# A fused decoder layer: scores taken two batches behind, last two batches handled singly, gate sums broadcast by TensorE

**Trace summary.** The page is one execution under the profiler, slowest core; times in us unless marked ns, Lnnn a source line. Parts: engine busy times, 40 slices in busy tenths (PEclk is TensorE's granted clock), DMA queues, the critical chain, the costliest instruction groups (busy, mean ns, idle before and its releaser), DMA issues. The chain is left out here.

```text
span 255.2 us, 6255 instructions
## 1 busy us (share of the span) xinstructions
PE 197.6 (77%) x2279; PEld 135.3 (53%) x2279; DVE 157.1 (62%) x383; ACT 122.8 (48%) x333; POOL 130.3 (51%) x246
## 2 busy tenths in 40 slices
PE   3899176899998999799889789969978987705511
PEld 2874022247476556666576556756755856604401
DVE  7399999764555344257854845675684564677340
ACT  1142355444355265276436656735855857304312
POOL 8979600656502592155792534366185274393341
PEclk9999869899999999799985999989999999555555
DMA  6660000000000200200020030040030030020000
GB/s 182 147 185 1 3 0 1 1 0 3 3 0 3 85 0 3 85 0 4 3 85 3 0 105 3 0 106 1 6 100 6 3 103 23 2 85 0 21 21 21
DMA packets 11454, 8.94 MB, mean 35 GB/s; under 512 B 2745, under 2 KB 10401, under 8 KB 11425
## 3 DMA queue, kind: packets, MB, share of 16 engines
q1 hardware_dynamic: 10432, 8.51, 11.2%
q10 hardware_dynamic: 992, 0.04, 0.2%
HBM read 7.47 MB, written 1.08 MB: 34 GB/s over the span
## 5 line engine op out<-in xcount | busy, mean ns | idle before, releaser
L1005 DVE TENSOR_REDUCE nm<-score 128x8 f32<-128x1024 f32 x32 | 39.0, 1222 | 24.1 <-PE score L604 24.0
L501 ACT ACTIVATE u<-score 128x1024 f32<-128x1024 f32 x32 | 32.6, 1018 | 27.7 <-PE score L616 27.7
L604 PE MATMUL score<-km,qf 32*128 32x512 f32 x128 | 36.2, 662 | 5.0 <-ACT u L501 3.0
L610 PE MATMUL score<-qm,kf 32*128 32x512 f32 x128 | 37.0, 652 | 0.0
L813 PE MATMUL bankPV<-u,vz 128*32 128x128 f32 x512 | 18.6, 290 | 6.5 <-ACT u L501 6.5
L286 POOL TENSOR_SCALAR qm<-qf,mcol 128x512 f32<-128x512 f32 x16 | 11.7, 749 | 23.0 <-DVE qf L993 16.9
L616 PEld LDWEIGHTS score<-nmT,sel 32*128 32x128 bf16 x256 | 10.9, 95 | 18.0 <-issue 18.0
L863 PE MATMUL bankY<-ctm,xt 128*128 128x33 f32 x128 | 18.4, 303 | 2.0 <-ACT y1s L515 0.6
L813 PEld LDWEIGHTS bankPV<-u,vz 128*32 128x32 f32 x512 | 14.0, 114 | 10.4 <-ACT u L501 8.6
L863 PEld LDWEIGHTS bankY<-ctm,xt 128*128 128x128 f32 x128 | 17.6, 220 | 3.2 <-DVE xt L1070 2.0
L813 PE MATMUL bankPV<-u,ez 128*32 128x128 f32 x512 | 18.7, 291 | 0.0
(11 more groups left out here) (236 smaller groups left out, 470.5 us busy)
## 6 DMA issues: line engine op xcount, KB each, us to landing
u<-gates_out SPq DMA_DIRECT2D x8, 512.0 KB, 4.0
xt<-in_x_dram SPq DMA_DIRECT2D x4, 256.0 KB, 3.8
cin<-in_ctx_dram SPq DMA_DIRECT2D x4, 256.0 KB, 4.7
out_dram<-abT SPq DMA_DIRECT2D x8, 128.0 KB, 2.6
xTr<-in_L_attn_convk_w_dram SPq DMA_DIRECT2D x1, 192.0 KB, 3.1
xTr<-in_L_attn_convq_w_dram SPq DMA_DIRECT2D x1, 192.0 KB, 3.4
pk<-in_L_attn_kproj_w_dram SPq DMA_DIRECT2D x1, 128.0 KB, 2.2
pq<-in_L_attn_qproj_w_dram SPq DMA_DIRECT2D x1, 128.0 KB, 3.1
```

The source lines that it names most:

```text
L501: nc.scalar.activation(prob[:, i % 2, k:k + 2, :].rearrange("p k s -> p (k s)"), sc[:, 512 * k:512 * (k + 2)], ACT.Exp, scale=SQ_SCALE).th ...
L604: ins = mm(sc[:, 512 * k:512 * (k + 1)], qf[r, n, :], km[r, n % (2 * CB)].rearrange("p j s -> p (j s)"), start=True, stop=True)
L610: mm(sc[:, 512 * k:512 * (k + 1)], kf[r, n, :], qm[r, n % (2 * CB)].rearrange("p j s -> p (j s)"), start=True, stop=False)
L1005: nc.vector.tensor_reduce(nm[:, i % 2, J * k:J * (k + 2)], sc[:, 512 * k:512 * (k + 2)].rearrange("p (h s) -> p h s", s=S), AX_X, ALU.max, ...
```

**Old kernel.**

| what | value |
|---|---|
| median of 3 runs | 257.17 us (253.48 to 258.87) |
| profiled execution | 257.06 us, span 255.2 us |
| PE busy | 197.6 us, 77% of the span |
| DVE busy | 157.1 us, 62% |
| POOL busy | 130.3 us, 51% |
| ACT busy | 122.8 us, 48% |
| mean granted TensorE clock | 0.88 |
| DMA | 8.94 MB, mean 35 GB/s |

**Computes.**

```python
x = layernorm(x + attention(x))      # 16 heads of 8; Q and K from a 3-tap conv of projections,
                                     # scores * tau + delta, tau and delta = sigmoid(conv(gelu(depthwise conv(x))))
x = layernorm(x + mlstm(x, ctx))     # 4 heads of 32: C = (q k^T / sqrt(32)) * exp(log_D - max log_D),
                                     # log_D from a running sum of log_sigmoid(forget gate) plus input gate,
                                     # divided by max(|row sum|, exp(-max)), then a norm per head
x = layernorm(x + ffn(x))            # 128 -> 128 with inputs and weights quantised in blocks of 32
```

**Modification.**

- The transposed scores run two batches behind the plain ones instead of one (three buffers for the maximum instead of two), so that batches 0 and 1 start with a step aa and the last two end with a step bb.
- The work behind pv goes in nine groups instead of eight pairs: seven pairs, then batch 14 and batch 15 singly. For these two the scanned gates do not travel through DRAM: a step ld writes the causal mask to PSUM and adds, with a one-hot row as weight, the gate sums of each head on all partitions; ScalarE exponentiates from PSUM with the other gate as bias.
- Q and the convolution heads of all chunks are placed ahead of or at the start of the loop; the order lists of all engines are new, the zero fills of vz and ez come after the first taps, and an unused diagonal build (diag) is dropped.
- GpSimd's three steps on the way to quantisation (the scale and the sum of z2, and zc) become one on GpSimd before the norm (hl) and two on VectorE (z2, and the subtraction in qa). Buffers are shared or ringed differently (y1s has five instead of three).

```diff
+GR = ((0, 2), (2, 2), (4, 2), (6, 2), (8, 2), (10, 2), (12, 2), (14, 1), (15, 1))
+NG = len(GR)
+GROUP_OF = {b0 + v: (p, v) for p, (b0, nb) in enumerate(GR) for v in range(nb)}
+
+BY_ROWS = (7, 8)
+
...
-TAU_BANK = ("S2", "S3", "PV", "PV")
-CONV_CHUNKS = ()
-CONV_BANK = ()
+TAU_BANK = ("S2", "P", "P", "P")
...
 PE_ORDER = """
-    tx.0 ab.0 hw.0 mT.0 mT.1 tx.1 wT.0 tx.2 wT.1 tx.3 K.0 del.0 K.1 Q.0 del.1 tau.0 del.2 tau.1 del.3 tau.2 v1.0 v2.0 tau.3 nmT.0 gw.0 Q.1 v1.1 edT.0 V.0
...
+    tx.0 ab.0 hw.0 mT.0 mT.1 tx.1 tau.0 wT.0 tx.2 del.0 wT.1 cT.0 K.0 K.1 tx.3 Q.0 tau.1 gw.0 aa.0 del.1 cg.0 Q.1 aa.1 nmT.0 tau.2 ow.0 del.2 tau.3 rc.0
+    v1.2 nmT.1 del.3 Q.2 edT.0 v1.3 Q.3 v2.2 V.0 edT.1 v2.3 edT.2 K.2 nmT.2 pv.0 nmT.3 v1.4 edT.3 V.1 pv.1 v1.5 cm.0 y1.0 v2.4 yT.0 cT.1 v2.5 nmT.4 cT.2
+    pv.2 v1.6 V.2 nmT.5 pv.3 v1.7 V.3 y1.1 v2.6 yT.1 K.3 nmT.6 v2.7 gF.0 cm.1 pv.4 v1.8 nmT.7 cm.2 pv.5 v1.9 gF.1 y1.2 qk.0 MT.0 V.4 v2.8 yT.2 hst.0 gF.2
...
+    ffn.2 gF.5 cm.6 v2.15 nmT.14 pv.12 MT.5 qk.4 cm.7 pv.13 nmT.15 hst.4 cm.8 qk.5 y1.6 dT.3 bb.14 yT.6 hst.5 bb.15 ffn.3 gF.6 pv.14 dT.4 qk.6 MT.6 y1.7
+    pv.15 yT.7 ffn.4 gF.7 y1.8 dT.5 ld.7 yT.8 hst.6 gF.8 ffn.5 qk.7 MT.7 ld.8 MT.8 hst.7 qk.8 hst.8 dT.6 ffn.6 dT.7 ffn.7 dT.8 ffn.8
 """
...
-    ident.0 zeros.0 consts.0 tapD.0 tapT.0 tapD.1 tapT.1 tapD.2 tapT.2 tapD.3 tapT.3 tapD.4 tapT.4 tapD.5 tapT.5 tapD.6 tapT.6 tapD.7 tapT.7 km.0 qm.0
...
+    ident.0 consts.0 tapD.0 tapT.0 tapD.1 tapT.1 zeros.0 tapD.2 tapT.2 tapD.3 tapT.3 tapD.4 tapT.4 tapD.5 tapT.5 km.0 km.1 qm.0 tapD.6 tapT.6 split.0
...
-                elif name == "z2":
-                    pool.wait_ge(hc_done, i + 1)
-                    pool.wait_ge(x1_done, i + 1)
+                elif name == "hl":
+                    nb = GR[i][1]
+                    pool.wait_ge(hs_done, i + 1)
                     if i == 0:
                         pool.wait_ge(fb_done, 1)
                     if i >= 2:
-                        pool.wait_ge(bn_done, i - 1)
-                    hf = hc[:, i % 2].rearrange("p b h d -> p b (h d)")
-                    link(nc.gpsimd.tensor_tensor(hf, hf, rows[:, 0, :].unsqueeze(1).to_broadcast([P, 2, D]), ALU.mult))
-                    nc.gpsimd.tensor_tensor(z2[:, i % 2], hf, x1[:, i % 2], ALU.add).then_inc(z2_done, 1)
-                elif name == "zc":
-                    pool.wait_ge(bn_done, i + 1)
-                    if i >= 2:
-                        pool.wait_ge(zb_done, i - 1)
-                        pool.wait_ge(qa_done, i - 1)
-                    for v in range(2):
-                        ins = nc.gpsimd.tensor_scalar(z2c[:, i % 2, v, :], z2[:, i % 2, v, :], mv[:, i % 2, v, 0:1], 1.0,
-                                                      ALU.subtract, ALU.mult)
-                    ins.then_inc(zc_done, 1)
+                        pool.wait_ge(z2_done, i - 1)
+                    nc.gpsimd.tensor_tensor(hsl[:, i % 2, 0:NH * nb].rearrange("p (h v) d -> p h v d", v=nb),
+                                            hs[:, i % 2, 0:NH * nb].rearrange("p (h v) d -> p h v d", v=nb)[:, :, :, 0:DH],
+                                            rows[:, 0, :].rearrange("p (h d) -> p h d", h=NH).unsqueeze(2).to_broadcast([P, NH, nb, DH]),
+                                            ALU.mult).then_inc(hl_done, 1)
...
+                elif name == "dec" and i not in BY_ROWS:
+                    w = NH * GR[i][1]
+                    act.wait_ge(dm_done, i + 1)
+                    t = dec[:, i % 2, 0:w * S]
+                    nc.scalar.activation(t, t, ACT.Exp).then_inc(dec_done, 1)
                 elif name == "dec":
-                    act.wait_ge(dm_done, i + 1)
-                    t = dec[:, i % 2].rearrange("p h s -> p (h s)")
-                    nc.scalar.activation(t, t, ACT.Exp).then_inc(dec_done, 1)
+                    act.wait_ge(ld_ps, BY_ROWS.index(i) + 1)
+                    act.wait_ge(g_done, i + 1)
+                    if i >= 2:
+                        act.wait_ge(cc_done, i - 1)
+                    for h in range(NH):
+                        ins = nc.scalar.activation(dec[:, i % 2, S * h:S * (h + 1)], pb[:, S * h:S * (h + 1)], ACT.Exp, bias=g[:, i % 2, h:h + 1])
+                    ins.then_inc(dec_done, 1)
...
+                elif name == "aa":
+                    free("S0", "S1", "S2", "S3")
+                    if i == 0:
+                        pe.wait_ge(km_done, 1)
+                        pe.wait_ge(q_sb, 1)
+                    score_a(i, (0, 1), aX)
+                    score_a(i, (2, 3), aY)
+                    held["S0"] = held["S1"] = (mX, i + 1)
+                    held["S2"] = held["S3"] = (mY, i + 1)
                 elif name == "v1":
-                    if i < B:
-                        free("S0", "S1")
-                        if i % CB == 0:
-                            pe.wait_ge(km_done, i // CB + 1)
-                            pe.wait_ge(q_sb, i // CB + 1)
-                        score_a(i, (0, 1), aX)
-                        held["S0"] = held["S1"] = (mX, i + 1)
-                    if i > 0:
-                        free("S2", "S3")
-                        if (i - 1) % CB == 0:
-                            pe.wait_ge(qm_done, (i - 1) // CB + 1)
-                        if i == 1:
-                            pe.wait_ge(consts, 1)
-                        score_b(i - 1, (2, 3))
-                        pe.wait_ge(nmT_sb, i)
-                        less_max(i - 1, (2, 3), bY)
-                        held["S2"] = held["S3"] = (eY, i)
+                    free("S0", "S1")
+                    if i % CB == 0:
+                        pe.wait_ge(km_done, i // CB + 1)
+                        pe.wait_ge(q_sb, i // CB + 1)
+                    score_a(i, (0, 1), aX)
+                    held["S0"] = held["S1"] = (mX, i + 1)
+                    free("S2", "S3")
+                    if i % CB == 2:
+                        pe.wait_ge(qm_done, i // CB + 1)
+                    if i == 2:
+                        pe.wait_ge(consts, 2)
+                    score_b(i - 2, (2, 3))
+                    pe.wait_ge(nmT_sb, i - 1)
+                    less_max(i - 2, (2, 3), bY)
+                    held["S2"] = held["S3"] = (eY, i - 1)
                 elif name == "v2":
-                    if i < B:
-                        free("S2", "S3")
-                        score_a(i, (2, 3), aY)
-                        held["S2"] = held["S3"] = (mY, i + 1)
-                    if i > 0:
-                        free("S0", "S1")
-                        score_b(i - 1, (0, 1))
-                        less_max(i - 1, (0, 1), bX)
-                        held["S0"] = held["S1"] = (eX, i)
+                    free("S2", "S3")
+                    score_a(i, (2, 3), aY)
+                    held["S2"] = held["S3"] = (mY, i + 1)
+                    free("S0", "S1")
+                    score_b(i - 2, (0, 1))
+                    less_max(i - 2, (0, 1), bX)
+                    held["S0"] = held["S1"] = (eX, i - 1)
+                elif name == "bb":
+                    free("S0", "S1", "S2", "S3")
+                    score_b(i, (0, 1, 2, 3))
+                    pe.wait_ge(nmT_sb, i + 1)
+                    less_max(i, (2, 3), bY)
+                    less_max(i, (0, 1), bX)
+                    held["S2"] = held["S3"] = (eY, i + 1)
+                    held["S0"] = held["S1"] = (eX, i + 1)
...
+                elif name == "ld":
+                    free("P")
+                    mm(pb[:], identb[:], maskb[:].unsqueeze(1).to_broadcast([P, NH, S]), start=True, stop=False)
+                    pe.wait_ge(nG_done, i + 1)
+                    for h in range(NH):
+                        ins = mm(pb[:, S * h:S * (h + 1)], ident[0:NH, h:h + 1].to_broadcast([NH, P]), nG[0:NH, i % 2, :], start=False, stop=(h == NH - 1))
+                    ins.then_inc(ld_ps, 1)
+                    held["P"] = (dec_done, i + 1)
...
+                elif name == "z2":
+                    nb = GR[i][1]
+                    w = NH * nb
                     dve.wait_ge(rh_done, i + 1)
-                    if i >= 2:
-                        dve.wait_ge(z2_done, i - 1)
-                    nc.vector.tensor_tensor(hc[:, i % 2].rearrange("p v h d -> p h v d"),
-                                            hs[:, i % 2].rearrange("p (h v) d -> p h v d", v=2)[:, :, :, 0:DH],
-                                            hn8[:, 5, :].rearrange("p (h v) -> p h v", v=2).unsqueeze(3).to_broadcast([P, NH, 2, DH]),
-                                            ALU.mult).then_inc(hc_done, 1)
+                    dve.wait_ge(hl_done, i + 1)
+                    link(nc.vector.tensor_tensor(hc[:, i % 2, 0:nb].rearrange("p v h d -> p h v d"),
+                                                 hsl[:, i % 2, 0:w].rearrange("p (h v) d -> p h v d", v=nb),
+                                                 hn8[:, 5, 0:w].rearrange("p (h v) -> p h v", v=nb).unsqueeze(3).to_broadcast([P, NH, nb, DH]),
```

(91 more changed lines are left out.)

483 lines of the change are left out of this document (248 added, 235 removed).

**Estimate beforehand.** The prediction took TensorE to set the pace in the loop and one pair's serial chain to set the end in the tail. Its sum: 257 - 10 (tail) - 5 (loop) - 2 (head) = 240 us, range 229 to 250.

**Outcome.** New time over old: 0.947, so faster.

The changed kernel takes 242.0 us (median of 4 runs) against 258.0 us for the kernel before (a fourth run, of 260.2 us, was added to its three): a ratio of 0.947, 95% interval 0.931 to 0.964. (Ratios leave disturbed executions out, medians do not.) The profiled execution took 241.9 us, with a span of 240.2 us, 15.0 us less than before.

What follows compares the result with a forecast made beforehand.

Steps and rivals of the forecast that it cites:

- -10 us predicted: Tail, from the end of the last score exponential to the end of the span: about 10 us shorter in sum.
- 7 us from the gap between the scan of the last gates and the decay exponential: Tail: a 10.6 us stretch, mostly DRAM trip and GpSimd mask work, gets a new path; about 7 us saved.
- 5 us from the stretch between the product hst and the end: Tail: 20.7 us for two batches; the last group has one, without three GpSimd steps ahead; 5 us less.
- 2 us for doubled small steps: Tail: batches 14 and 15 each pay small steps' fixed costs, and group 14 crosses 15 on VectorE; 2 us back.
- the estimate of 3 us for the new path: Tail, scan to decay exponential: a few small matmuls and four short exponentials replace the old path, estimated at 3 us.
- the way to a slower kernel: Tail: two full single-batch chains add 8 us, part of the case of about 262 us; slower had chance 0.05.
- predicted -5 us through shorter waits on exponentials: Loop: about half of TensorE's 11.3 us of waits on exponentials and the mLSTM product recovered, say 5 us.
- the longer distance lets the exponential end before its product comes up: Loop: with the longer distance a batch's exponential ends before its product with V; say 5 us recovered.
- predicted -2 us: Head: later zero fills and no diagonal build bring first taps forward, maxima stand between the last taps; about -2 us.
- the strongest way to a slower kernel: Head: first exponential waits about 8 us for last delta taps behind maxima and projections on VectorE; slower had chance 0.05.

**Why the prediction of 240 us came out: the saving at the end right, the lengths of the stages wrong.**

**Main cause of the outcome.** The kernel went from 258.0 to 242.0 us (ratio 0.947, 95% interval 0.931 to 0.964), and this gain hangs on the end of the kernel: batches 14 and 15 go through gates, mLSTM, norms, feed-forward and store singly, with their gate sums spread by one-hot matmuls instead of a trip through DRAM. With that end alone put back (a last pair, gates through DRAM) and everything else of the change kept, the kernel took 256.0 us, a ratio of 0.989 (0.975 to 1.004), and TensorE again waited 15.0 us for the quantised input of the feed-forward product, against 5.0 us in the changed kernel and 16.3 us before. With the single batches kept and only the DRAM trip back it took 248.3 us (0.966). So roughly 5 us come from the one-hot sums and 6 us from the single batches. The serial chain shows it as well: from the end of the last scan of the gates to the end of the span 34.1 us passed before, 32.0 us with the end put back, 28.9 us with only the DRAM trip back, and 23.3 us in the changed kernel. What the new end would bring by itself in the kernel before was not run. The parts do not simply add up: with the transposed scores one batch behind in the changed kernel it took 289.5 us, so its new orders need the distance of two batches, which alone in the kernel before brought nothing (ratio 1.011).

**The end: -10 us predicted, two savings right, the cost too small.** The prediction took 7 us from the gap between the scan of the last gates and the decay exponential, and 5 us from the stretch between the product hst and the end, less 2 us for doubled small steps. Measured from scan end to decay end: 11.3 us before, 5.0 us after, so 6.3 us instead of 7; the estimate of 3 us for the new path was short, since TensorE began the mask 1.2 us after the scan, mask and sums took 2.6 us at half clock, and the four exponentials 1.1 us. From hst to the end: 20.7 us before, 16.1 us after, 4.6 us instead of 5. The step that failed is the 2 us of cost: ahead of that scan, from the end of the last exponential to the end of the scan, 14.2 us passed before and 22.3 us after, so 8 us. With the old end put back it was 20.8 us, so most of this comes with the rest of the change and not with the single batches. (The prediction had named 8 us there as the way to a slower kernel, but for two full single-batch chains.) That is why the stage as a whole became only 2.7 us shorter (48.3 to 45.6 us). TensorE's idle time in it fell by 10.4 us (26.3 to 15.9), but that is no proof of the -10 us: 5.3 us of it are filled with the new one-hot and mask matmuls.

**The loop: predicted -5 us through shorter waits on exponentials; the direction was right, the reason and the size were not.** The waits on exponentials went from 9.5 to 0.3 us, more than the half that was forecast. But the step "the longer distance lets the exponential end before its product comes up" failed as it was put: with the distance of two alone in the kernel before, the waits were 9.1 us (8.8 us in the same window before) and the time rose by 1.1% (0.4 to 1.7%). The waits went only together with the new orders, which place the product with V after later scores; that this place is the reason was not run by itself. And the recovered time went partly into new waits, 8.4 us in the loop of the changed kernel (4.2 on VectorE's maxima, 1.7 on its gates, 1.3 on the attention output, 1.2 on the gate biases), so that TensorE's idle time in the loop fell by 2.4 us and not 5. The step that failed is that a wait taken away is time gained.

The loop's length still fell by 13.7 us. TensorE's busy time in it fell by 11.3 us. Part of that is clock: in the profiled execution of the kernel before, these 4 us windows of the loop (us, busy of TensorE, clock) were partly at half clock,

```profile
104.00:108.00 4.00, 3.11 (x64) 0.64 0.36 135
...
132.00:136.00 4.00, 4.00 (x27) 0.56 0.02 4
136.00:140.00 4.00, 4.00 (x22) 0.59 0.00 0
...
168.00:172.00 4.00, 2.36 (x49) 0.75 0.59 129
172.00:176.00 4.00, 3.58 (x53) 0.82 0.02 9
```

which with 0.93 from 108 to 112 us adds up to at most 6.8 us lost (4 us times the missing share, summed), while the loop of the changed kernel ran at 1.00 throughout. The other 4 to 5 us are a remainder; work has moved out of the loop in both directions (24 matmuls of the scores in the head instead of 16, 114 of the product with V behind the last exponential instead of 64). Whether the change as such keeps the clock up stays open: the kernel before with the distance of two had a loop at 0.99 and was no faster, and the changed kernel with the score halves of neighbouring batches taken batch by batch had half-clock stretches from 128 us and from 188 us.

**The head: predicted -2 us, measured +1.4 us.** With later zero fills, no diagonal build and the first taps ahead of the weight folding in VectorE's list (not separated by a run), the first gelu starts at 10.7 us instead of 15.9. But the last one starts at 54.6 us instead of 47.2, since maxima and projections stand between the last taps on VectorE, which the prediction had named as the strongest way to a slower kernel. Little of these 7.4 us was lost, since only 3.6 us instead of 9.6 lie between that last gelu and the first exponential: the scores that had stood there were done. The step that failed weighed the earlier start and not the later end.

**The sum.** 240 us predicted, 242.0 us measured. By the stages that the prediction itself set, every term missed: -2, -5 and -10 us were forecast for head, loop and end, and their lengths moved by +1.4, -13.7 and -2.7 us. That these misses cancel to 2 us is in part luck, since nothing in the prediction said that work would leave the loop, and in part one and the same shift: TensorE's busy time fell by 11.3 us in the loop and rose by 3.6 us in the head and 7.7 us at the end. Cut at the end of the last scan of the gates, the terms fit better: up to it 5 us of gain were forecast (-2, -5 and the 2 us of cost) and 4.3 us measured, behind it 12 us forecast and 10.7 us measured. This cut was chosen after the measurement.

**What bounds the tail now.** After TensorE's gap from 201.6 to 205.7 us the clock fell to half and stayed there. From then on TensorE worked without a break until 223 us, and the chain that ended last runs on it, so its half clock costs time. With seven spare matmuls in the gap the clock stayed at 1.00 until about 223 us, and from TensorE's first step on the gates to the end 29.7 us passed instead of 34.6 us. But the spare matmuls took 6.2 us in a gap of 4.1 us and delayed that step by 2 us, so the part behind the last exponential became 3 us shorter in the profile, and the time of the whole kernel (242.4 us) did not differ. A filler cut to the gap was not run.

**What to carry to other kernels.**

Where a pipelined loop ends in one long serial chain, look at the last group first: smaller groups and a path without DRAM were worth about 11 us of 258 here, while the rest of the change without them gave no gain that could be measured. When work is shifted between stages, neither the lengths of the stages nor the idle time of the bounding engine tells what a part was worth: the last stage became 2.7 us shorter, and its idle time fell by 10.4 us, half of it filled with matmuls that the change added. The time behind a fixed step of the last chain (10.7 us less behind the last scan) came closest to what the run without the new end showed. A longer pipeline distance gained nothing here as long as its consumer stood where it was.

**What the runs showed of the hardware.**

A tiny operation of VectorE can take eight times its usual time beside GpSimd. The gate step L1080 of the changed kernel (128x8 outputs; shortest, median, longest in ns):

```profile
L1080 DVE SCALAR_TENSOR_TENSOR gb<-y1s,rs,gc x16: 211/224/1853, 81.9 to 209.7; 128x8 f32<-128x8 f32 x16
```

The longest one in the timeline of the changed kernel (start, us, engine, line, what):

```profile
202.13 1.94 POOL L391 TENSOR_TENSOR dec<-dec,g 128x1024 f32<-128x1024 f32 x1
202.24 1.85 DVE L1080 SCALAR_TENSOR_TENSOR gb<-y1s,rs,gc 128x8 f32<-128x8 f32 x1
```

It ends within 0.02 us of the end of GpSimd's operation, which began 0.11 us earlier. It stands on the chain that ended last, and it makes up nearly half of TensorE's 4.1 us wait for the gates (nlf) of batch 14, in which the clock fell. The Trainium skill, page "SBUF — State Buffer", section "Who interferes with whom", says that a VectorE instruction with two inputs in SBUF contends with a GpSimd instruction that reads SBUF, and that the later one is blocked until the first is done. The trace agrees: 1.85 us instead of 0.22 us. The kernel before shows the same on another step: its quantising multiplication L897 (128x256) took 1.96 us beside a 1.89 us operation of GpSimd that began 0.21 us earlier, and 0.42 us at 235.7 us, where no operation of GpSimd was under way when it began. So a large GpSimd operation is cheap only where VectorE's chain does not need a step beside it.

TensorE's clock showed its two levels (1.00 and 0.50 in the rows, 2.4 and 1.2 GHz). In the changed kernel TensorE was idle from 201.6 to 205.7 us; the clock stood at 1.00 until 203.5 us, was at 0.50 from 204 us, and stayed there to the end, although TensorE was busy throughout from 205.7 to 223 us (us, busy, clock):

```profile
208.00:212.00 4.00, 4.00 (x18) 0.50 0.12 35
212.00:216.00 4.00, 4.00 (x20) 0.50 0.00 0
216.00:220.00 4.00, 4.00 (x22) 0.50 0.00 0
```

With seven spare 128x512 matmuls in the gap, TensorE's rows stood at 1.00 from 208 to 220 us. The Trainium skill, page "TensorE: Matmul & The Clock Gate", Part 1, says that the gate sets the rate by how busy the engine has been. That the clock falls in a gap agrees with this; that it stayed at half through this busy stretch does not follow from it, and no run here shows why.
